# Attention with routed experts: the b1 transpose moved, pieces handed from ScalarE to GpSimd, the next weights asked for later

### What is the reference?

```python
x = x + cross_attention(layernorm(x), ctx, tau, delta)      # x: (2, 1024, 256), 16 heads
z = layernorm(x)
top1 = argmax(softmax(z @ router_w + router_b))             # 8 experts
out = 0
for i in range(8):
    h = z @ w1[i] + b1[i]                                   # (.., 2048)
    a, g = split(h, 2)
    y = (a * sigmoid(g)) @ w2[i] + b2[i]
    out = out + where(top1 == i, y, 0)
x = x + out
```

### Which lines change?

`turn_b1` moves from step (0, 4) to (0, 21) and `split_biases` from (0, 8) to (1, 6), with the store of the parts and the waits that guard the shared banks and buffers moved along. In the first quarter GpSimd copies pieces 2 and 3 of the mixed tiles 2, 3 and 4 (counted from 0), ScalarE none of them; the copies for the third mixed tile come after the fourteenth gather. VectorE does its piece copy of the step after a mixed tile ahead of `gated`. The weights of the second quarter are asked for one expert at a time as tile 11 to tile 18 are transposed, instead of tile 2, 4, ... 16.

```diff
-TURN_B1, SPLIT_BIASES = (0, 4), (0, 8)
+TURN_B1, SPLIT_BIASES = (0, 21), (1, 6)
...
+        def pieces_of(k, act):
+            first = min(k + 1, MIXED_TILES) - min(k + 1, 2)
+            return k + 1 - first if act else k + 1 + first
...
-                if c == 1:
+                if c == 2:
                     store_biases()
...
             for e in range(EXPERTS):
-                sp.wait_ge(xin_ready, 2 * e + 2)
+                sp.wait_ge(xin_ready, SLOT_TILES - EXPERTS + e + 1)
                 load_experts(1, e, e + 1)
...
-            def copy_piece(k):
-                at = piece_at(k, PIECES - 1)
+            def copy_piece(k, c):                       # GpSimd
+                at = piece_at(k, c)
                 wait_piece(pool, k)
-                if k < MIXED_TILES:
-                    experts[k] = pool.value_load(...)
-                pool.tensor_copy(piece_w[:, k % 2, PIECES - 1, :], ...).then_inc(pieces_pool, 1)
+                if experts[at] is None:
+                    experts[at] = pool.value_load(...)
+                pool.tensor_copy(piece_w[:, k % 2, c, :], ...).then_inc(pieces_pool, 1)
...
             for j in range(SLOT_TILES):
                 gather(j)
-                if j == 5:
-                    copy_piece(1)
+                if j == 4:
+                    copy_piece(1, 3)
+                if j == 13:
+                    copy_piece(2, 2)
+                    copy_piece(2, 3)
...
                 for k in pieces_due(n, 0):
-                    copy_piece(k)
+                    if k == 2:
+                        continue
+                    if k < MIXED_TILES:
+                        copy_piece(k, 2)
+                    copy_piece(k, 3)
...
                 if c == 3:                              # turn_x, TensorE
                     pe.wait_ge(q_low, KD)
                     pe.wait_ge(mt_copied, KD)
-                    pe.wait_ge(b1_copied, 1)
...
-                if t > 0 and t % TPC == 0:              # turn_o, TensorE
+                if t == 0:
+                    pe.wait_ge(b1_copied, 1)
+                elif t % TPC == 0:
                     pe.wait_ge(logits_done, t)
-                elif t > 0 and c < CHUNKS - 1:
+                elif c < CHUNKS - 1:
                     pe.wait_ge(x2_done, t)
...
             def turn_b1():
                 pe.wait_ge(s_b1, 16)
-                pe.wait_ge(q_low, KD)
+                pe.wait_ge(q_low, KD * (CHUNKS - 1))
...
-                    pe.wait_ge(pieces_act, k_mixed + 1)
+                    pe.wait_ge(pieces_act, pieces_of(k_mixed, True))
                     pe.wait_ge(pieces_dve, 2 * (k_mixed + 1))
-                    pe.wait_ge(pieces_pool, k_mixed + 1)
+                    pe.wait_ge(pieces_pool, pieces_of(k_mixed, False))
...
                 for k in pieces_due(n, 1):              # ScalarE
-                    copy_piece(k)
+                    if k >= MIXED_TILES:
+                        copy_piece(k)
...
             def hots_of(c):                             # VectorE
                 settle()
+                dve.wait_ge(bias_stored, 32)
...
+                for k in pieces_due(n, 1):              # VectorE
+                    copy_piece(k, 1)
                 gated(n)
                 for i in whole_down:
                     add_y(i)
                 for k in pieces_due(n, 0):
                     copy_piece(k, 0)
-                for k in pieces_due(n, 1):
-                    copy_piece(k, 1)
```

More of the change, by code:

```diff
@@ L805, in _ @@
                                    const_of("token_number")[:, t:t + 1], ALU.is_equal, ALU.mult).then_inc(last_hots, 1)
-            experts = [None] * MIXED_TILES
-            def copy_piece(k):
-                at = piece_at(k, PIECES - 1)
+            experts = [None] * (WHOLE_TILES + MIXED_PIECES)
+            def copy_piece(k, c):
+                at = piece_at(k, c)
                 wait_piece(pool, k)
-                if k < MIXED_TILES:
-                    experts[k] = pool.value_load(tile_expert[0:1, at:at + 1], min_val=0, max_val=EXPERTS - 1)
-                pool.tensor_copy(piece_w[:, k % 2, PIECES - 1, :], piece_weights(k, experts[k % MIXED_TILES])).then_inc(pieces_pool, 1)
+                if experts[at] is None:
+                    experts[at] = pool.value_load(tile_expert[0:1, at:at + 1], min_val=0, max_val=EXPERTS - 1)
+                pool.tensor_copy(piece_w[:, k % 2, c, :], piece_weights(k, experts[at])).then_inc(pieces_pool, 1)
             pool.wait_ge(tables_done, 1)
-            copy_piece(0)
+            copy_piece(0, 3)
             pool.wait_ge(routed, 1)
```

### What does the profiler show before the change?

One profiled execution on the slowest core, in us unless ns is written; L12 is line 12 of the kernel. 1 busy time (PEld: TensorE's weight loads), 2 busy tenths in 40 slices (PEclk: granted clock), 3 DMA queues, 4 the chain that ended last, 5 costly groups with the idle time before them and its releaser, 6 DMA issues.

```text
span 458.6 us, 8484 instructions
## 1 busy us (share of the span) xinstructions
PE 403.0 (88%) x3026; PEld 266.4 (58%) x3026; DVE 241.3 (53%) x659; ACT 220.8 (48%) x409; POOL 118.1 (26%) x146
## 2 busy tenths in 40 slices
PE   7969429899899799979939999999999999999992
PEld 3535214356455345645716667777697677867771
DVE  3958606567767762876113555245444444445531
ACT  3216206755556556113524555465565556555540
POOL 5457105001011010346731112011210211136442
PEclk9989759999999999997968999999999999999998
DMA  6548390053001383023962421191005700001111
GB/s 210 139 130 187 82 277 24 4 130 90 29 25 53 99 312 116 0 103 91 315 215 69 139 83 58 57 421 74 2 2 222 328 1 1 2 15 56 48 47 46
DMA packets 26024, 49.32 MB, mean 108 GB/s; under 512 B 7491, under 2 KB 17727, under 8 KB 25983
## 3 DMA queue, kind: packets, MB, share of 16 engines
q1 hardware_dynamic: 21778, 40.53, 27.4%
q0 software_dynamic: 2688, 7.26, 4.8%
q10 hardware_dynamic: 1516, 0.99, 0.9%
HBM read 34.41 MB, written 6.93 MB: 90 GB/s over the span
## 4 chain that ended last, share of the span: by engine, by line
PE 69%; DVE 8%; issue 5%; ACT 5%; SPq 4%; DMA 3%; another core or an unknown queue 2%; ACTq 1%; POOL 0%; DVEq 0%
PE bank L1225 19%; PE bank L1262 10%; PE bank L1217 8%; PE bank L1253 4%; PE bank L1056 4%; PE bank L969 3%; PE bank L979 3%; PE bank L918 2%; ACT probs L1348 2%; DVE row_max L1589 2%; PE bank L879 2%; PE bank L957 2%; SPq L614 2%; PE bank L1031 2%
## 5 line engine op out<-in xcount | busy, mean ns | idle before, releaser
L1225 PEld LDWEIGHTS bank<-slot_rows,w_now 128*128 128x128 f32 x832 | 100.7, 192 | 6.1 <-issue 3.0
L1225 PE MATMUL bank<-slot_rows,w_now 128*128 128x128 f32 x832 | 102.3, 276 | 1.2 <-issue 0.7
L1856 DVE SCALAR_TENSOR_TENSOR act_ut<-bank,b_of,gate 128x128 f32<-128x128 f32 x104 | 31.7, 346 | 86.4 <-ACT gate L1463 86.4
L1589 DVE TENSOR_REDUCE row_max<-bank 128x3 f32<-128x462 f32 (+1 forms) x96 | 53.1, 579 | 30.9 <-PE bank L918 30.5
L813 POOL COPY piece_w<-w_sb 128x1536 f32 x20 | 29.3, 1466 | 149.0 <-PE bank L1253 135.2
L1348 ACT ACTIVATE probs<-bank 128x512 f32<-128x512 f32 x80 | 45.9, 598 | 40.1 <-PE bank L957 32.5
L1439 ACT ACTIVATE w_now<-w_sb 128x1024 f32 x52 | 54.9, 1057 | 12.0 <-issue 11.6
L1262 PE MATMUL bank<-w_sb,act_ut 128*128 x208 | 56.0, 393 | 0.0
L1463 ACT ACTIVATE gate<-bank,b_of 128x128 f32<-128x128 f32 x104 | 32.4, 365 | 40.2 <-PE bank L1225 36.6
L1262 PEld LDWEIGHTS bank<-w_sb,act_ut 128*128 128x128 f32 x208 | 35.4, 190 | 17.0 <-issue 12.7
L1217 PE MATMUL bank<-piece_w,slot_rows 128*32 128x512 f32 x320 | 39.8, 612 | 0.0
(11 more groups left out here) (192 smaller groups left out, 534.8 us busy)
## 6 DMA issues: line engine op xcount, KB each, us to landing
w_sb<-in_weights_dram SPq DMA_DIRECT2D x32, 768.0 KB, 9.1
q_stack<-q_split SPq DMA_DIRECT2D x18, 256.0 KB, 4.7
rows<-row_buf SPq DMA_DIRECT2D x17, 256.0 KB, 2.0
x_sb<-in_x_dram SPq DMA_DIRECT2D x4, 512.0 KB, 5.4
k_stack<-k_split SPq DMA_DIRECT2D x12, 77.0 KB
q_stack<-q_split ACTq DMA_DIRECT2D x6, 128.0 KB, 3.2
q_stack<-q_split SPq DMA_DIRECT2D x6, 128.0 KB, 2.4
ctx_sb<-in_ctx_t_dram SPq DMA_DIRECT2D x1, 320.0 KB, 6.3
```

Source lines behind the costliest of these rows:

```text
L1225: ins = pe.matmul(h_ps[j % RING][:, P * m:P * (m + 1)], w1_now[:, whole_count(n) % 2, k, P * m:P * (m + 1)], slot_rows[:, tile_at(n), P * ...
L1589: dve.tensor_reduce(row_max[:, c % 2, m, t, first:first + k], score_bank(c, i)[:, 0:k * CTX].rearrange("p (h s) -> p h s", s=CTX), AX_X, A ...
L1856: ins = dve.scalar_tensor_tensor(act_ut[:, whole_count(n) % RING, m, :], h_ps[j % RING][:, P * m:P * (m + 1)], b1_of[:, q, tile_at(n), m:m ...
```

### How fast was the old version?

| | before |
|---|---|
| time, median of 3 runs | 461.3 us (460.4 to 463.02) |
| the profiled execution | 460.37 us, span 458.6 us |
| TensorE matmul busy | 403.0 us (88%) |
| VectorE busy | 241.3 us (53%) |
| ScalarE busy | 220.8 us (48%) |
| GpSimd busy | 118.1 us (26%) |
| TensorE's share of the chain that ended last | 69% |
| mean granted TensorE clock | 0.955 |

### What was expected?

It took idle waits on the path in the attention stage and the expert stage's first quarter as what the change could win: 461.3 - 13.5 - 9 - 2 + 1.5 = 438.3 us; predicted 438.5 us, range 432 to 447 us.

### Did it help?

Faster: a run takes 3.3% less time than it did.

The changed kernel took 448.67 us (median of 10 runs, 444.75 to 452.75) beside 463.69 us for the kernel before on the same chip (460.05 to 467.07). The ratio is 0.9671, with a 95% interval of 0.9618 to 0.9723: 15 us faster, where 23 us had been forecast. The profiled execution took 443.55 us, the fastest of the changed kernel's. Some executions of a kernel fall in a slower state of the chip: the medians and ranges above count them, while every ratio, and every range of times given for an experiment, goes without them.

The account below looks back on a forecast made before the run.

Parts of the forecast that it names:

- the wait for b1: Attention stage: TensorE stands 13.69 us before the transpose of b1, on the path; moving it 17 steps later removes this.
- a better clock: Attention stage: products run slower after the b1 wait (1.92 us against 1.02 us for two); about 1 us gained.
- work that would meet its own loads: Attention stage: work moved up by the lost b1 wait now meets its own loads; 1 us taken off the gain.
- the standstill of ScalarE: Expert stage, first quarter: ScalarE's 8.96 us stall, taken for a queued fetch, goes with later weights; 9 us including low clock.
- the price of the late weights: Turn to the second quarter: last weights asked for two tiles later, VectorE's copy waits for all eight; 1.5 us charged.
- The moved copies: Expert stage: VectorE's 0.95 us piece copy leaves the path of three tiles and ScalarE loses three copies; 2 us gained.
- the case that only the standstill stays: Expert stage, first quarter: only ScalarE's stall with the unnamed releaser remains; 447 us, no separate chance given.
- the worst case: q loads hold attention for the same 13 us, the unnamed stall stays, late weights land 5 us late: 466 us; slower 0.02.

### Why was the prediction wrong?

The kernel became faster, as forecast, but by 15 us where 23 us were forecast; the time of 448.67 us lies 1.7 us above the range.

**Main cause of the gain: the wait for b1.** The forecast was that the 13.69 us in which TensorE stood before the transpose of b1 would go, and that this wait was on the path. That held: everything up to the first mixed tile of the expert stage moved up by 13.67 us, and with the transpose, the split and the store of b1 alone put back TensorE stood 13.90 us again and the ratio to the kernel before was 0.9942 instead of 0.9671. The forecast added 1 us for a better clock and took off 1 us for work that would meet its own loads. The first came to nothing: the products behind this place ran at the lower clock without the gap and with it (2.06 us and 1.92 us for the same two). The second can't have cost much either, as the whole stretch gained 13.67 us.

**The step that failed first: the standstill of ScalarE behind the first mixed tile of the expert stage, put down to an instruction fetch that queues behind four weight loads and the gathers, with 9 us to win by asking for the weights later.** The size of the standstill was read rightly: from the third to the sixth tile the kernel before took 20.44 us where the steady pace is 11.01, 9.4 us more. But the change left 4.3 us of it (14.87 us beside a pace of 10.58); the stretch gave 5.57 us, and for another reason. ScalarE waited for a signal of TensorE: in the kernel before, SyncE waited for the same count and went on at the same 234.53 us, 8.1 us after the end of the work in TensorE's record, and no instruction fetch was on the DMA queues from 225 to 237 us. Only two weight loads had been asked for by then. The signals are late while GpSimd issues a row of gathers, one each 1.25 us with no other work between them. With the weight loads moved back among the gathers the standstill was the same (5.54 and 2.72 us instead of 5.11 and 2.63). With thirteen gathers in a row instead of nine the stretch grew by 5.95 us to 20.82, and with the gathers spread by waits the standstill was gone (10.57 us). What shortened it in the changed kernel was the break in the row, the piece copies that now come after the fourteenth gather, which leave nine gathers in a row instead of twelve. The later loads had no part in it. How much the shorter row gains is known to some 3 us: four traces with nine in a row have 14.87, 15.11, 15.00 and 17.90 us for the stretch, and the last of these, with the b1 transpose put back, is not explained.

**The step that failed second: the price of the late weights, set at 1.5 us.** The weights of the second quarter are asked for as tiles 11 to 18 are transposed. Their price was 4.88 us. The prediction had the mechanism, the last load behind VectorE's copy for the next quarter, but sized it too small. The last of the eight loads was issued at 259.4 us and needed 4.21 us, VectorE stood 5.93 us for it and TensorE 3.00 us; the products after that gap took 3.65 us instead of 1.95, which is the clock's part (the granted clock was 0.69 of full speed from 265.5 to 271 us). With the request two tiles sooner, or at its old place, the stretch took 19.71 and 19.72 us, as in the kernel before. This part of the change is a plain loss: with the weights early and all else as changed the ratio to the kernel before is 0.9495 instead of 0.9671, and the profiled execution took 439.52 us instead of 443.55.

**The moved copies.** Their gain was forecast at 2 us; with ScalarE's copies on GpSimd and VectorE's copy ahead of its products, the pace went from 11.01 to 10.58 us for three tiles. That is 1.3 us over the three such stretches from the sixth to the fifteenth tile; 0.9 us more there is the first stretch (11.95 us before): its first sixteen products took 2.83 us behind the standstill and take 1.88 us now. These two were not tried one by one, so their shares are open.

The prediction had set 447 us for the case that only the standstill stays. The measured 448.67 us lies near it by chance: the standstill stayed by half, and the late weights cost three times what that sum has for them. Its 466 us for the worst case leave out the 2 us of the moved copies, which hang on none of its conditions; by its own terms it is 464 us.

In sum: -13.7 for b1, -5.6 for the standstill, -2.2 for the pace, +4.9 at the turn of the quarter, -16.6 us up to the second quarter, beside 16.9 us between the spans. How a row of gathers holds back TensorE's signals is not settled by these runs: they show that it does, for how long, and that it ends 3.0 to 3.5 us after the last issue, but not which path is shared.

### What carries over to other kernels?

A wait for a small load in the middle of a program that all engines follow in order can cost its full length, so put such a use behind work that is ready; here it was worth 13.7 us. Ask for weights as early as their buffer allows, unless a run shows that the traffic hurts: here asking later kept the loads from the gathers, which gained nothing, and cost 4.9 us. Don't let one engine issue a long row of gathers while the others need each other's signals: break the row with other work, and look what then waits for that engine, as the spread row gained 4.3 us at one place and lost 2.35 at another. Where an engine stands with an unnamed releaser, look whether a second engine that waits for the same count goes on at the same time, before a cause is named.

### What was not expected of the hardware?

- While GpSimd's gathers are issued one each 1.25 us, TensorE's signals came 8.1 us late to ScalarE and SyncE, and the next one 10.7 us late to ScalarE (kernel before). In six traces the standstill ended 3.0 to 3.5 us after the last issue of the row: issue at 234.07, copy at 237.33 us before; 215.48 and 218.44 after; 216.44 and 219.48 with the weights early; 217.78 and 220.80 with them two tiles sooner; 230.55 and 233.66 with b1 early; 225.05 and 228.52 with thirteen in a row. That is before the last gather's data have landed: this takes 3.5 to 3.7 us from its issue in four of these traces and 5.5 us in the kernel before, where the standstill ended 3.3 us after the issue. The Trainium skill, "Perfetto Trace Analysis", section "DMA Instruction — SWDGE (GPSIMD)", says that the profiler ends such an instruction when its descriptors are written, before the data have moved; the trace agrees that the record ends before the data have moved, with 0.95 us for the instruction and 3.6 us to landing (changed kernel).
- The same two products took 2.06 us without a gap before them and 1.92 us behind a gap of 13.7 us, at a granted clock of 0.72 and 0.73. Without the gap TensorE had been granted full speed from 40 to 52 us, and its gaps from 48 to 52 us were 0.7 us at most.
